# The centring of a layer norm in VectorE's three-operand form, and the transposed maxima of eight heads in another PSUM bank

## The chip, the cores and the metric

One core of a Trainium2 chip. The time is the device time of one execution in microseconds (us), the median of several runs. The engines are TensorE (PE; PEld is its loading of weights), VectorE (DVE), ScalarE (ACT), GpSimd (POOL) and the queue of SyncE (SP), which issues DMAs. SBUF is the memory that all of them work in, and PSUM, 8 banks of 512 float32 per partition, is where PE writes and where DVE and ACT read.

## What is computed

A layer of a transformer for 32 batches of 112 rows by 256, with a context of 375 rows by 256 for each batch: cross attention with 16 heads of depth 16, then a mixture of 8 experts of which each row takes one.

```python
def attention(v, k, q, mask, ...):
    qh = _split_heads(q @ wq_w + wq_b, b, sq)
    kh = _split_heads(k @ wk_w + wk_b, b, sk)
    vh = _split_heads(v @ wv_w + wv_b, b, sk)
    logits = einsum('bhqd,bhkd->bhqk', qh, kh) / sqrt(DEPTH) + mask * NEG_BIG
    attn = softmax(logits, axis=-1)
    ...
x = x + attention(ctx, ctx, _layernorm(x), mask, ...)
x = x + experts(_layernorm(x), ...)
```

`_layernorm` subtracts a row's mean and divides by its standard deviation. The experts' part scales the rows again, takes logits of 8 experts, and computes one expert for each row.

## The kernel before

The kernel is written engine by engine: each engine has its own program, and the programs meet at semaphores. So the order on each engine is the order in which its lines are written, and a waiting instruction holds everything behind it on its engine. There are two stages. The attention stage runs to about 590 us, with one step for each batch; the expert stage follows.

A step works on several batches at once: `st.batch(0)` is the batch whose scores are made, `st.batch(-1)` the next one, whose keys and queries are projected, `st.batch(1)` the one before, whose softmax and product with the values run, and `st.batch(2)` and `st.batch(3)` those whose attention output is projected and whose second layer norm is finished. `st.exists(lag)` leaves out what doesn't exist at either end. The first steps are written out, the middle ones stand in loops of two. From batch 16 on (`DIRECT`) POOL puts its split of the experts' second weights elsewhere; this divides the stage into an earlier and a later half.

The scores are made in four quads of four heads. For each quad PE writes four matmuls into the four banks of `shared_bank` (`scores`, L1251); the first two of these banks also serve as `proj_bank`. DVE takes, bank by bank, the row maximum of each head (`row_maxima`, L1738: one instruction that reads the bank, and one that reads out the accumulator and raises `max_ready`). Between two quads PE uses the same banks for other work: projections of keys, values and queries, and transpositions. `bank_free(st, quad, r)` is its wait for the maximum of bank r of that quad. The softmax is then computed from transposed scores, into which the maxima go as an added row: `transpose_maxima(st, 0, 0)` (L1266) transposes the maxima of the first eight heads, which the quads 0 and 1 gave, ACT copies them to SBUF (`copy_maxima`, L971), and SP moves them (L559).

On PE the third quad goes: `scores(st, 2)`, two chunks of transposed scores, `transpose_maxima(st, 0, 0)`, `project_queries` (L1359, L1362), `project_attention` (L1387), a chunk of transposed scores, `values(st, 1, 2)`, `scores(st, 3)`. The queries are written to `proj_bank[0]`, and the transposed maxima to columns 256 to 367 of the same bank. So PE waits for the first maximum of the third quad, and ACT copies the maxima only when the queries are written: PE must not write a bank that ACT reads. The query chain then goes on with ACT's split of the queries in a high half (`queries_high`, L995), DVE's low half (`queries_low`, L1690), DVE's part of the experts' logits (`gate_of_x`, L1699), the residual and the logits (`add_residual`, L1764, L1769), and `scores(st, 3)` waits for these.

`centre` (L1746) is DVE's last part of the second layer norm of `st.batch(3)`. It stands after the maxima of the second quad and ahead of `keys_low` (L1682), the low half of the next batch's keys, for which `scores(st, 2)` waits. It reads 112 rows of 256 float32 in SBUF, subtracts the mean `mv2[:, 0:1]` and multiplies by the factor `ln2`, both one number for each partition. POOL's `split_w2` (L710, L711, L713) runs at about the same time.

Of the kernel before, what the change touches and what calls it, by code (L numbers as in the profile page):

```python
# [5 lines left out]
ALU = mybir.AluOpType  # L6
# [10 lines left out]
B, T, D = 32, 112, 256  # L17
S, CHUNKS = 375, 3
# [5 lines left out]
HPT = H // DT  # L24
# [16 lines left out]
GROUPS = ((0, 0), (0, 1), (1, 0))  # L41
MAX_ROW = 32 * len(GROUPS)
MAX_SCALE = 32768.0
MAX_AT = 256
PAIRS = P // (2 * DH)
SCALE_K, SCALE_Q, SCALE_V = 64.0, 64.0, 64.0
SCALE_SCORES = SCALE_K * SCALE_Q
# [130 lines left out]
def build(nc, x, ctx, mask, wq, bq, wk, bk, wv, bv, wo, bo, rms_w, gate_w, w1, b1, w2, b2, out):  # L178
# [10 lines left out]
    with ExitStack() as stack:  # L189
# [3 lines left out]
        def sem(name):  # L193
            return stack.enter_context(nc.semaphore(name))
# [7 lines left out]
        def carve(which, parts, *shape):  # L202
            n = 1
            for d in shape:
                n *= d
            n += n % 2
            if which == "a" and used["a"] + n > arena_a.shape[1]:
                which = "b"
            at = used[which]
            used[which] += n  # L210
            arena = arena_a if which == "a" else arena_b
            assert used[which] <= arena.shape[1], (which, used)
            n = 1
            for d in shape:
                n *= d
            flat = arena[0:parts, at:at + n]
            if len(shape) == 1:
                return flat
            names = "abcd"[:len(shape)]
            return flat.rearrange(f"p ({' '.join(names)}) -> p {' '.join(names)}",  # L220
                                  **{k: v for k, v in zip(names, shape)})
# [52 lines left out]
        row_tile = [carve("a", T, 2 * D) for _ in range(2)]  # L274
# [41 lines left out]
        mv2 = carve("b", T, 2)  # L316
        var2 = carve("b", T, 1)
        ln2 = carve("b", T, 1)
# [64 lines left out]
        scoreT_bank = [ps[:, c, :] for c in range(CHUNKS)]  # L383
        shared_bank = [ps[:, CHUNKS + r, :] for r in range(QUAD)]
        proj_bank = shared_bank[0:2]
        tail_bank = shared_bank[2]
        max_bank = [proj_bank[0][0:HPT, MAX_AT:MAX_AT + T], scoreT_bank[CHUNKS - 1][0:HPT, 0:T]]
        out_bank = ps[:, 7, :]
        rank_bank, count_bank, token_bank = ps[:, 0, :], ps[:, 1, :], ps[:, 2, :]

# [52 lines left out]
        queries_ready = sem("queries_ready")  # L443
# [28 lines left out]
        centred_ready = sem("centred_ready")  # L472
# [446 lines left out]
        def _(act):  # L919
# [38 lines left out]
            def exponentials(st, quad, chunks):  # L958
                b = st.batch(1)

                wait_count(act, pv_done, QUADS * b + quad - 1)
                for c in chunks:
                    n, u = ROWS[c], CHUNKS * quad + c
                    act.wait_ge(scoresT_ready, UNITS * b + u + 1)
                    nc.scalar.activation(probsT[u % PROB_BUFFERS][0:n], scoreT_bank[c][0:n, 0:QUAD * T], ACT.Exp,  # L965
                                         scale=1.0 / SCALE_SCORES).then_inc(probs_ready, 1)

            def copy_maxima(st, lag, j):

                act.wait_ge(maxT_ready[j], st.batch(lag) + 1)  # L970
                nc.scalar.activation(max_rows[j], max_bank[j], ACT.Copy, scale=1.0 / MAX_SCALE).then_inc(max_copied[j], 1)  # L971
# [10 lines left out]
            def keys_high(b, par, j, bank=proj_bank[0]):  # L982

                act.wait_ge(keys_ready, DT * b + j + 1)
                wait_count(act, k_spilled, 16 * (b - 1) if not isinstance(b, int) or b > 1 else 0)
                wait_count(act, scores_ready, QUADS * (b - 1) if not isinstance(b, int) or b > 1 else 0)
                nc.scalar.activation(k_parts[par][:, 0, j, 0:S], bank[:, 0:S], ACT.Identity,  # L987
                                     bias=bk_sb[:, j:j + 1]).then_inc(k_high_ready, 1)
# [15 lines left out]
            def copy_values(b, par, c):  # L1004

                act.wait_ge(values_ready, CHUNKS * b + c + 1)

                wait_count(act, pv_done, QUADS * (b - 1) if not isinstance(b, int) or b > 1 else 0)
                bank, n = (proj_bank[1] if c < CHUNKS - 1 else proj_bank[0]), ROWS[c]
                nc.scalar.activation(v_aug[par][0:n, c, :, 0:DH],  # L1010
                                     bank[0:n, (c % 2) * D:(c % 2 + 1) * D].rearrange("p (h d) -> p h d", h=H),
                                     ACT.Copy, scale=1.0 / SCALE_V).then_inc(values_copied, 1)

            def copy_heads(st):
                b = st.batch(2)
                act.wait_ge(pv_done, QUADS * (b + 1))
                wait_count(act, heads_ready, b)
                nc.scalar.activation(oT, out_bank[:, 0:4 * T].rearrange("p (g t) -> p g t", g=4),
                                     ACT.Copy).then_inc(out_copied, 1)
# [19 lines left out]
            def step(st):  # L1039

                if st.exists(2):
                    copy_heads(st)
                if st.exists(1):
                    exponentials(st, 0, (0,))
                    copy_maxima(st, 1, 1)
                    exponentials(st, 0, (1,))
                if st.exists(-1):
                    keys_high(st.batch(-1), st.parity(-1), 0)
                if st.exists(1):
                    exponentials(st, 0, (2,))  # L1050
                if st.exists(0):
                    copy_values(st.batch(0), st.parity(0), 0)

                if st.exists(1):
                    exponentials(st, 1, (0,))
                    exponentials(st, 1, (1, 2))
                if st.exists(-1):
                    keys_high(st.batch(-1), st.parity(-1), 1)
                if st.exists(2):
                    copy_attention(st)  # L1060
                if st.exists(0):
                    copy_values(st.batch(0), st.parity(0), 1)

                if st.exists(-2):
                    context_high(st.batch(-2), st.parity(-2), st.half(-2), 0)
                if st.exists(3):
                    copy_factor(st)

                if st.exists(1):
                    exponentials(st, 2, (0,))  # L1070
                    exponentials(st, 2, (1, 2))
                if st.exists(-1):
                    act.wait_ge(queries_ready, st.batch(-1) + 1)
                if st.exists(0):
                    copy_maxima(st, 0, 0)
                if st.exists(-1):
                    queries_high(st.batch(-1))
                if st.exists(-2):
                    normalize_queries(st.batch(-2), st.parity(-2))

                if st.exists(1):
                    exponentials(st, 3, (0,))
                    exponentials(st, 3, (1, 2))
                if st.exists(0):
                    copy_values(st.batch(0), st.parity(0), 2)
                if st.exists(-2):
                    copy_queries_in(st.batch(-2))
                if st.exists(-2):
                    context_high(st.batch(-2), st.parity(-2), st.half(-2), 1)
# [62 lines left out]
        def _(pe):  # L1152
# [54 lines left out]
            def bank_free(st, quad, r):  # L1207

                if st.exists(0):
                    pe.wait_ge(max_ready, H * st.batch(0) + QUAD * quad + r + 1)  # L1210
# [44 lines left out]
            def transpose_maxima(st, lag, j):  # L1255
                b = st.batch(lag)
                if j == 0:

                    bank_free(st, 2, 0)
                else:  # L1260

                    pe.wait_ge(max_ready, H * (b + 1))
                    if not st.in_loop and b == 0:
                        pe.wait_ge(b1_copied, 1)
                    wait_count(pe, probs_ready, UNITS * b)
                pe.transpose(max_bank[j], maxima[:, HPT * j:HPT * (j + 1)], ident[0:T, 0:T]).then_inc(maxT_ready[j], 1)  # L1266
# [332 lines left out]
        def _(dve):  # L1599
# [143 lines left out]
            def centre(st):  # L1743
                b, par = st.batch(3), st.parity(3)
                dve.wait_ge(ln2_rstd, b + 1)
                nc.vector.tensor_scalar(row_tile[par][:, 0:D], row_tile[par][:, D:], mv2[:, 0:1], ln2, ALU.subtract,  # L1746
                                        ALU.mult).then_inc(centred_ready, 1)

            def divide_heads(st):
                b = st.batch(2)  # L1750
# [89 lines left out]
            def over_experts(ap):  # L1840
# [33 lines left out]
                                                in1=double_ends[:, 1], op0=ALU.add, op1=ALU.add))  # L1874
            link(nc.vector.scalar_tensor_tensor(out=shift_e, in0=bounds[:, 0, 0], scalar=float(P), in1=shift_base,
                                                op0=ALU.mult, op1=ALU.subtract))
# [19 lines left out]
            for c in range(B // PLACED):  # L1896
# [9 lines left out]
                                                op0=ALU.add, op1=ALU.add))  # L1906
            assert done[0] == R_GATHER, done
            link(nc.vector.scalar_tensor_tensor(out=single_end[0:1], in0=double_ends[0:1, 1], scalar=-1.0 / P,
                                                in1=bounds[0:1, 1, 0], op0=ALU.mult, op1=ALU.add))
# [98 lines left out]
```

## Time and profile before

| | |
|---|---|
| median of 3 runs | 817.28 us (817.12 to 819.26) |
| the profiled execution, its own time | 819.78 us |
| its span, from the first to the last instruction | 817.9 us |
| mean granted TensorE clock | 0.971 |
| PE busy | 757.6 us (93%) |
| DVE busy | 565.0 us (69%) |
| POOL busy | 567.3 us (69%) |
| ACT busy | 446.2 us (55%) |

The span is what the rows are placed in; the time of an execution has a little more around it. A busy share is a mean over both stages. Where an engine stands idle, the rows say for how long and, if that can be told, which engine's instruction ended the wait; "issue" means that nothing in the profile shows a reason.

### The profile page before, as it was taken

To read this page: it belongs to the slowest core of one execution; us is meant where nothing else is said; L and a number is where in the kernel's file an instruction comes from. 1 tells how busy PE (TensorE), PEld (TensorE's weight loads), DVE (VectorE), ACT (ScalarE), POOL (GpSimd) and SP (SyncE) were. 2 spreads that over 40 slices of the span, in tenths; PEclk is the share of its full clock that TensorE was granted. 3 is DMA by queue.
4 is the path that set the end of the run, shared out by engine and by line. 5 is a ranking of instruction groups with operands and counts; after the bars stand their busy time and mean duration, and the time that the engine had idled before them with its cause. 6 is when DMAs were issued, how large, how long until landed. Compare 5 with 4: busy or idle time off the path is not lost. (4 is left out here: it accounts for less than half of the span.)

```text
span 817.9 us, 27670 instructions
## 1 busy us (share of the span) xinstructions
PE 757.6 (93%) x8232; PEld 525.9 (64%) x8233; DVE 565.0 (69%) x1821; ACT 446.2 (55%) x1096; POOL 567.3 (69%) x779
## 2 busy tenths in 40 slices
PE   5799999999999999999999999998419999999995
PEld 4466666666666666666666666665218777777773
DVE  4556777777777777777777777775466777777664
ACT  3266766666666666666666666665304333333241
POOL 3867777777677776677767777665527777777661
PEclk9889999999999999999999999999759999999999
DMA  5556565666556666567665676543162223222220
GB/s 166 167 146 189 160 176 155 178 183 190 155 160 177 188 179 181 172 187 201 188 188 165 190 193 200 166 143 97 47 232 71 84 87 84 81 83 88 72 75 13
DMA packets 99526, 119.78 MB, mean 146 GB/s; under 512 B 13989, under 2 KB 89679, under 8 KB 98960
## 3 DMA queue, kind: packets, MB, share of 16 engines
q1 hardware_dynamic: 92480, 105.96, 45.5%
q0 software_dynamic: 6160, 12.88, 5.3%
q8 instruction: 27, 0.44, 0.2%
q10 hardware_dynamic: 832, 0.27, 0.2%
q14 instruction: 27, 0.22, 0.1%
HBM read 83.81 MB, written 36.06 MB: 147 GB/s over the span
## 5 line engine op out<-in xcount | busy, mean ns | idle before, releaser
L965 ACT ACTIVATE arena_b<-ps 128x448 f32<-128x448 f32 (+1 forms) x320 | 165.8, 539 | 102.0 <-PE ps L1292 98.5
L1738 DVE CUSTOM_DVE_ANT_0 arena_w<-ps,arena_w 112x375 bf16<-112x375 f32 x256 | 140.5, 549 | 105.1 <-PE ps L1251 88.8
L1738 DVE CUSTOM_DVE_ANT_0 arena_b<-ps,arena_w 112x375 bf16<-112x375 f32 x256 | 139.9, 546 | 0.2
L1287 PE MATMUL ps<-arena_w 112*128 112x448 bf16 x384 | 137.5, 358 | 0.7 <-ACT arena_b L971 0.7
L1292 PE MATMUL ps<-arena_b 97*128 97x224 f16 x768 | 137.4, 260 | 0.0
L1137 ACT ACTIVATE arena_b<-ps,b_sb 128x256 f32<-128x256 f32 (+1 forms) x168 | 63.0, 437 | 122.4 <-PE ps L1536 122.4
L722 POOL TENSOR_TENSOR arena_w<-arena_w 128x448 f16<-128x448 f16 x64 | 65.4, 1042 | 65.5 <-ACT arena_w L995 65.3
L1536 PE MATMUL ps<-arena_b,w_parts 128*128 128x256 f16 (+1 forms) x1008 | 103.2, 256 | 1.7 <-DVE arena_b L1937 1.6
L1292 PEld LDWEIGHTS ps<-arena_b 97*128 97x128 f16 x768 | 75.8, 99 | 42.8 <-issue 0.8
L1536 PEld LDWEIGHTS ps<-arena_b,w_parts 128*128 x1008 | 86.9, 97 | 15.1 <-issue 2.2
L728 POOL TENSOR_TENSOR arena_b<-arena_b 128x512 f16<-128x512 f32 x64 | 55.8, 872 | 53.6 <-ACT arena_b L979 53.6
L1559 PE MATMUL ps<-arena_w,arena_b 128*128 x280 | 92.1, 379 | 0.0
L1308 PE MATMUL ps<-arena_b 128*17 128x112 f32 (+1 forms) x2560 | 86.8, 261 | 0.0
L1338 PE MATMUL ps<-arena_w,arena_b 128*128 128x256 f16 x576 | 80.6, 277 | 1.1 <-DVE arena_b L1738 1.1
L1324 PE MATMUL ps<-arena_b,arena_w 128*128 128x375 f16 x384 | 75.9, 336 | 0.8 <-DVE arena_b L1738 0.8
L1562 PE MATMUL ps<-arena_w,arena_b 128*128 x280 | 76.3, 273 | 0.0
L1308 PEld LDWEIGHTS ps<-arena_b 128*17 128x17 f32 (+1 forms) x2560 | 53.7, 97 | 22.9 <-issue 17.7
L1338 PEld LDWEIGHTS ps<-arena_w,arena_b 128*128 128x128 f16 x576 | 54.3, 99 | 14.3 <-DVE arena_b L1738 8.2
L881 POOL DMA_INDIRECT arena_b<-centred_rows,arena_b x35 | 36.4, 1039 | 33.0 <-DVE arena_b L1912 16.7
L1251 PE MATMUL ps<-arena_b,arena_w 32*112 32x375 f16 x512 | 48.4, 366 | 9.3 <-DVE gate_logits L1699 1.6
L987 ACT ACTIVATE arena_b<-ps,arena_w 128x375 f16<-128x375 f32 x64 | 36.8, 576 | 36.5 <-PE ps L1324 36.5
L1287 PEld LDWEIGHTS ps<-arena_w 112*128 112x128 bf16 x384 | 37.2, 97 | 27.7 <-issue 19.9
(209 smaller groups left out, 1458.6 us busy)
## 6 DMA issues: line engine op xcount, KB each, us to landing
arena_b<-k_spill SPq DMA_DIRECT2D x96, 192.0 KB, 3.4
arena_b<-in_L_ffn_W SPq DMA_DIRECT2D x64, 256.0 KB, 3.7
k_spill<-arena_b SPq DMA_DIRECT2D x32, 384.0 KB, 2.6
arena_b<-in_ctx SPq DMA_DIRECT2D x32, 375.0 KB, 3.4
arena_b<-q_spill SPq DMA_DIRECT2D x96, 112.0 KB, 3.7
arena_w<-in_x SPq DMA_DIRECT2D x64, 112.0 KB, 3.4
q_spill<-arena_w SPq DMA_DIRECT2D x32, 224.0 KB, 2.0
w_spill<-arena_b SPq DMA_DIRECT2D x16, 256.0 KB, 2.5
```

Of the source, the lines that this page charges most:

```text
L722: pool.tensor_tensor(q_parts[par][:, part], q_split[:, part].unsqueeze(2).to_broadcast([P, DT, 2, T]), rows, ALU.mult).then_inc(q_parts_re ...
L965: nc.scalar.activation(probsT[u % PROB_BUFFERS][0:n], scoreT_bank[c][0:n, 0:QUAD * T], ACT.Exp, scale=1.0 / SCALE_SCORES).then_inc(probs_r ...
L1137: last = nc.scalar.activation(h_act[g % H_BANKS][:, i * n:(i + 1) * n], ps[:, 1 + g % H_BANKS, i * n:(i + 1) * n], ACT.Silu, bias=b1_sb[:, ...
L1287: pe.matmul(scoreT_bank[c][:, 0:QUAD * T], mask_parts[:, c * P:(c + 1) * P], spread_ident.rearrange("p h t -> p (h t)"), start=True, stop= ...
L1292: mm = pe.matmul(scoreT_bank[c][:, 2 * i * T:2 * (i + 1) * T].rearrange("p (a t) -> p a t", a=2), k_stack[par][0:MAX_ROW + 1, r, quad // 2 ...
L1308: mm = pe.matmul(out_bank[32 * r:32 * r + VW, quad * T:(quad + 1) * T], v_aug[par][0:n, c, QUAD * quad + r, :], probsT[u % PROB_BUFFERS][0 ...
L1324: mm = pe.matmul(bank[:, 0:S], wk_parts[:, w_part, k, j * P:(j + 1) * P], ctx_parts[par][:, c_part, k, 0:S], start=k == 0 and n == 0, stop ...
L1338: mm = pe.matmul(bank[:, (c % 2) * D:(c % 2 + 1) * D], ctx_parts[par][:, c_part, k, c * P:(c + 1) * P], wv_parts[:, w_part, k, :], start=k ...
L1536: mm = pe.matmul(ps[:, 1 + g % H_BANKS, c * n:(c + 1) * n], w1_parts[:, w_part, bass.ds(e, 1), k, f * P:(f + 1) * P].rearrange("p o f -> p ...
L1559: pe.matmul(ps[:, 5 + t % 2, :].rearrange("p (s d) -> p s d", s=2), hidden_high, w2_parts[:, bass.ds(e, 1), f // 2, :, f % 2, :].rearrange ...
L1562: mm = pe.matmul(ps[:, 5 + t % 2, D:2 * D], hidden_low, w2_parts[:, bass.ds(e, 1), f // 2, 0, f % 2, :].rearrange("p o d -> p (o d)"), sta ...
L1738: nc.vector.tensor_tensor_reduce(out=masked_scores[r % 2], in0=shared_bank[r][0:T, 0:S], in1=mask_bias, scale=-1.0, scalar=3.4e38, op0=ALU ...
```

## The change

Two edits. `centre` becomes a `scalar_tensor_tensor`: the mean stays a scalar of each partition, and the factor becomes the third operand, a tensor in SBUF that is spread over the 256 columns with a step of zero. And the transposed maxima of the first eight heads go to the first columns of `proj_bank[1]`, the bank beside that of the queries; so `transpose_maxima` waits for the second maximum of the third quad in place of the first, and ACT's wait for the queries ahead of the copy is taken out.

```diff
-MAX_AT = 256
...
-        max_bank = [proj_bank[0][0:HPT, MAX_AT:MAX_AT + T], scoreT_bank[CHUNKS - 1][0:HPT, 0:T]]
+        max_bank = [proj_bank[1][0:HPT, 0:T], scoreT_bank[CHUNKS - 1][0:HPT, 0:T]]
...
                     exponentials(st, 2, (1, 2))
-                if st.exists(-1):
-                    act.wait_ge(queries_ready, st.batch(-1) + 1)
                 if st.exists(0):
                     copy_maxima(st, 0, 0)
...
                 b = st.batch(lag)
                 if j == 0:
 
-                    bank_free(st, 2, 0)
+                    bank_free(st, 2, 1)
                 else:
...
             def centre(st):
                 b, par = st.batch(3), st.parity(3)
                 dve.wait_ge(ln2_rstd, b + 1)
-                nc.vector.tensor_scalar(row_tile[par][:, 0:D], row_tile[par][:, D:], mv2[:, 0:1], ln2, ALU.subtract,
-                                        ALU.mult).then_inc(centred_ready, 1)
+                nc.vector.scalar_tensor_tensor(
+                    out=row_tile[par][:, 0:D], in0=row_tile[par][:, D:], scalar=mv2[:, 0:1],
+                    in1=ln2.to_broadcast([T, D]), op0=ALU.subtract, op1=ALU.mult).then_inc(centred_ready, 1)
```

No instruction changes its place in the queue of its engine. On ACT the waits change, here in the loop's step, from the last exponentials of the third quad to the normalised input (the line numbers after the change are lower by one or three). Before:

```order
L965 ACTIVATE arena_w<-ps 119x448 [waits scoresT_ready]
L1073 REGISTER_ALU
L971 ACTIVATE arena_b<-ps 8x112 [waits maxT_ready0,queries_ready]
L995 ACTIVATE arena_w<-ps,arena_w 128x112 [waits q_parts_ready,queries_ready]
L995 ACTIVATE arena_w<-ps,arena_w 128x112
L1001 REGISTER_ALU [waits xnT_ready]
L1002 ACTIVATE arena_w<-arena_w,arena_b 112x256 [waits shift_ready]
```

And now:

```order
L964 ACTIVATE arena_w<-ps 119x448 [waits scoresT_ready]
L970 ACTIVATE arena_b<-ps 8x112 [waits maxT_ready0]
L991 REGISTER_ALU
L994 ACTIVATE arena_w<-ps,arena_w 128x112 [waits q_parts_ready,queries_ready]
L994 ACTIVATE arena_w<-ps,arena_w 128x112
L1000 REGISTER_ALU [waits xnT_ready]
L1001 ACTIVATE arena_w<-arena_w,arena_b 112x256 [waits shift_ready]
```

The copy of the maxima (8x112) waits for their transposition alone; the first instruction that waits for the queries is the split of the queries behind it.

## Rows read from the trace of the kernel before

**Rows 1.** The page, part 1: busy time, share of the span, instructions.

```profile
PE 757.6 (93%) x8232; PEld 525.9 (64%) x8233; DVE 565.0 (69%) x1821; ACT 446.2 (55%) x1096; POOL 567.3 (69%) x779
```

**Rows 2.** Line L1738, who waited for it: us in all, times.

```profile
  PEld ps L1266: 7.0, 32
```

**Rows 3.** Timeline of PE's loads: start, us, line, tile, [idle before <-releaser].

```profile
305.46 0.14 PEld L1251 LDWEIGHTS ps<-arena_b,arena_w 32*112 32x112 f16 x4 [0.41 <-issue]
...
306.65 0.08 PEld L1266 LDWEIGHTS ps<-ident,arena_b 112*8 112x8 f32 x1 [0.19 <-DVE arena_b L1738]
...
310.32 0.14 PEld L1251 LDWEIGHTS ps<-arena_b,arena_w 32*112 32x112 f16 x4 [0.34 <-issue]
```

**Rows 4.** Timeline of DVE in the same step.

```profile
306.51 0.08 DVE L1738 DVE_READ_ACCUMULATOR2_ANT arena_b<- 112x1 f32 x1
...
306.98 0.08 DVE L1738 DVE_READ_ACCUMULATOR2_ANT arena_b<- 112x1 f32 x1
...
308.97 0.58 DVE L1690 SCALAR_TENSOR_TENSOR arena_w<-ps,arena_w 128x112 f16<-128x112 f32 x2 [0.97 <-ACT arena_w L995]
...
309.92 0.16 DVE L1769 TENSOR_TENSOR gate_logits<-ps,gate_logits 112x8 f32 x1
```

**Rows 5.** Timeline of ACT in the same step.

```profile
308.21 0.25 ACT L971 ACTIVATE arena_b<-ps 8x112 f16<-8x112 f32 x1 [0.86 <-PE ps L1362]
308.37 0.56 ACT L995 ACTIVATE arena_w<-ps,arena_w 128x112 f16<-128x112 f32 x2
```

**Rows 6.** Timeline of all engines around a centring of the earlier half.

```profile
286.51 0.41 DVE L1746 TENSOR_SCALAR arena_w<-arena_w,arena_b 112x256 f32<-112x256 f32 x1
286.62 1.24 POOL L713 TENSOR_TENSOR arena_w<-arena_b,arena_w 128x512 f32 x1 [0.18 <-POOL arena_w L711]
...
287.02 0.61 DVE L1682 SCALAR_TENSOR_TENSOR arena_b<-ps,arena_w,arena_b 128x375 f16<-128x375 f32 x1
...
288.27 0.13 PEld L1251 LDWEIGHTS ps<-arena_b,arena_w 32*112 32x112 f16 x4 [0.18 <-issue]
```

**Rows 7.** Timeline of all engines around a centring of the later half.

```profile
303.49 1.27 DVE L1746 TENSOR_SCALAR arena_w<-arena_w,arena_b 112x256 f32<-112x256 f32 x1
303.52 1.09 POOL L713 TENSOR_TENSOR arena_b<-arena_b 128x512 f16<-128x512 f32 x1
...
304.68 0.60 DVE L1682 SCALAR_TENSOR_TENSOR arena_b<-ps,arena_w,arena_b 128x375 f16<-128x375 f32 x1
```

**Rows 8.** Timeline of PE's loads: the third quad's scores of four other steps.

```profile
84.90 0.16 PEld L1251 LDWEIGHTS ps<-arena_b,arena_w 32*112 32x112 f16 x4 [0.24 <-issue]
...
494.07 0.14 PEld L1251 LDWEIGHTS ps<-arena_b,arena_w 32*112 32x112 f16 x4 [0.39 <-issue]
...
511.14 0.14 PEld L1251 LDWEIGHTS ps<-arena_b,arena_w 32*112 32x112 f16 x4 [0.29 <-issue]
...
528.04 0.16 PEld L1251 LDWEIGHTS ps<-arena_b,arena_w 32*112 32x112 f16 x4 [0.24 <-issue]
```

**Rows 9.** Groups of DVE's instructions by shape: busy us, mean ns | idle before.

```profile
L1952 DVE SCALAR_TENSOR_TENSOR arena_b<-arena_b 128x512 f16<-128x512 f32 x70 | 49.2, 702 | 2.4
...
L1949 DVE TENSOR_SCALAR arena_b<-arena_b 128x512 f16<-128x512 f32 x70 | 31.8, 454 | 29.5 <-ACT arena_b L1137 28.6 <-issue 0.2
...
L1973 DVE SCALAR_TENSOR_TENSOR arena_b<-arena_b 128x256 f32<-128x256 f32 x35 | 17.2, 491 | 1.2
L1963 DVE SCALAR_TENSOR_TENSOR arena_b<-ps,arena_b 128x256 f32<-128x256 f32 x35 | 14.9, 425 | 27.4 <-PE ps L1562 27.4
```

**Rows 10.** Timeline after the last step (DVE, POOL), and line L746: ns min/median/max.

```profile
585.50 0.61 DVE L1847 TENSOR_TENSOR arena_b<-gate_logits,arena_b 112x256 bf16<-112x256 f32 x1
...
585.55 0.92 POOL L746 TENSOR_TENSOR arena_b<-arena_b,arena_w 112x1 f32<-112x1 f32 x1
...
L746 POOL TENSOR_TENSOR arena_b<-arena_b,arena_w x32: 548/548/918, 73.9 to 585.6; 112x1 f32<-112x1 f32 x32
```

**Rows 11.** The chain that ended last, after the steps: start, us, what.

```profile
587.42 0.59 DVE arena_w L1746
```

## The prediction

> **What bounds the kernel now.** I read the page first. TensorE (PE) is busy for 757.6 of 817.9 us, the other engines for far less [rows 1]. Such a share does not say which engine decides a given moment, so the next views are the waits and then one step of the attention stage, instruction by instruction. 32 batches pass through that stage, one per step. It is a ring: PE makes scores, VectorE (DVE) takes row maxima from the banks, PE may write a bank only when its maximum has been taken, and so on. The waits show where PE stands still for DVE: the load of the transposed maxima (L1266) waits 32 times, once a batch, for a row maximum of L1738, 7.0 us together [rows 2]. So a microsecond that PE loses at one of these places is lost to the step, unless a later place of the same step was going to wait anyway. This is the question for the change.
>
> One step shows two such places. L1266 loads at 306.65. The accumulator read of the first row maximum of that quad starts at 306.51 and takes 0.08, so it ends at 306.59, 0.06 before the load; the next row maximum's read starts at 306.98 and ends at 307.06 [rows 3, 4]. The scores of the last quad start at 310.32 after a gap of 0.34 [rows 3], while the same load after the same kind of work has a gap of 0.18 where nothing holds it [rows 6]. The 0.16 above that is a wait for the chain through the queries: queries projected, ACT's copy of the maxima at 308.21, ACT's split of the queries at 308.37 [rows 5], DVE's low halves at 308.97, and DVE's L1769, which ends at 309.92 + 0.16 = 310.08 [rows 4].
>
> **The bank of the maxima.** L1266 now writes the bank beside, so it waits for the second row maximum of the quad. It will load 0.06 after 307.06, at 307.12: **0.47 later**, which is the distance of the two accumulator reads [rows 3, 4]. Behind it in PE's queue stand the query projection, the attention projection, the third quad's values and then the last scores, so all of these move by 0.47. DVE itself is not held, and goes on to its third and fourth maximum.
>
> In exchange ACT no longer waits for the queries before it copies the maxima. Today this copy stands at the head of the query chain: it starts at 308.21, and the split of the queries follows 0.16 later [rows 5]. Then the copy falls between the last exponential and the queries, where ACT idles now for 0.86 [rows 5], and the split starts as soon as the queries are there. The query chain therefore moves by 0.47 - 0.16 = 0.31. PE, for its part, could start the last scores at 310.32 - 0.16 = 310.16 today if only its own gap counted; 0.47 later is 310.63, and the chain gives 310.32 + 0.31 = 310.63. Both say the same: **+0.31 a step**. The maxima of the last quad, the third chunk of values and the next batch's scores follow that point and wait for nothing that comes from elsewhere at a fixed time, so the loss is passed on. 31 steps project queries: 31 x 0.31 = 9.6. The last step projects none, has no query chain to win back from, and pays 0.47. Sum **+10.1 us**. The copy reaches the sync queue (SP) earlier, and the transfer of the maxima with it; nobody waits for that transfer, so this is worth nothing. The bounds of the step's price are 0.31 by the above and 0.47, if the gap of 0.34 before the last scores is not a wait at all.
>
> **The centring.** The present form takes 0.41 where it has its way and 1.27 where it does not [rows 6, 7]. In the earlier half of the stage it starts ahead of GpSimd's (POOL's) L713, here by 0.11, and is through at once; then the scores of the third quad have the plain gap of 0.18 [rows 6]. In the later half its lead over L713 is 0.03 here, and it ends at 304.76, 0.15 after L713's end at 304.61: it was shut out for the whole of that instruction [rows 7]. Then the keys' low halves (L1682) run until 305.28 and the scores of the third quad start at 305.46 after a gap of 0.41 [rows 3, 7]. This costs 0.41 - 0.18 = 0.23 a step, and only there. Twelve steps have it, the last at 494.07 with 0.39; three more have a part of it, at 84.90, 511.14 and 528.04, with 0.24, 0.29 and 0.24 [rows 8].
>
> The three-operand form on as wide a row, both inputs in SBUF and one pointer scalar, takes 0.49 in the expert stage [rows 9]. The form itself is thus 0.08 slower than 0.41. In the earlier half this is free: the scores of the third quad start at 288.27, and L1682 ended at 287.63 [rows 6]. What matters is whether POOL shuts it out too. The trace of before has no such pair in the attention stage. In the routing stage it has one the other way round: a DVE operation with two SBUF inputs (L1847, 0.61) started 0.05 ahead of POOL's L746, which then took 0.92 in place of 0.548 [rows 10]. So such a form takes part in the shutting-out, and the bounds are these. If it gets in first: 0.49, and 12 x 0.22 + 0.11 + 2 x 0.06 = 2.9, so **-2.9 us**. If POOL still gets in first, it waits for L713's end and then passes one element at a time where the present form passes two (512 elements: 0.70 against 0.45, so 0.25 apart, and about 0.13 for 256 [rows 9]): 15 such steps x 0.13 = +2.0 us.
>
> I take the first, by a narrow margin. The present form lost with a lead of 0.03 and won with one of 0.11 [rows 6, 7]. The waiting form ended only 0.15 after L713, too short for passing 256 elements (0.13 or more, above) and reading two pointer scalars (0.12, below), so it had read its scalars before it was shut out; it reaches for the port only after that. The new form reads one scalar in place of two, and a scalar costs 0.06 (0.49 with one against 0.43 without [rows 9]). So it reaches for the port 0.06 earlier, as the present form would with a lead of 0.09: between the two, nearer to the one that won.
>
> The Trainium skill (SBUF — State Buffer, section "Who interferes with whom") says that a DVE instruction with two SBUF inputs contends with a GpSimd instruction that reads SBUF, that the one which issues first has the shared ports for its whole length, and that the other is blocked completely. By that rule the three-operand form escapes nothing, and where POOL stays first the sum is +12.2 in place of the forecast. The pair in the routing stage agrees with blocking (0.92 against 0.548 [rows 10]); "first" can't mean the recorded start, by which DVE was ahead by 0.03 and was shut out [rows 7].
>
> After the steps one centring stands on the chain that ended last, at 587.42 with 0.59 [rows 11]; the new form makes it up to 0.13 longer: +0.1.
>
> **Sum.** 10.1 - 2.9 + 0.1 = **+7.3 us**. The profiled execution took 819.78, so it would take 827.1. It lies 2.5 above the median of the runs, 817.28, and I forecast the median: **824.6 us**.
>
> **The rivals.**
> *The centring is still shut out* (the edit doesn't do what its form suggests). For it: the pair of rows 10 and POOL's unchanged place 0.03 behind it; against it: the scalar read less. 10.1 + 2.0 + 0.1 = +12.2, that is **829.5 us**. A mix of both, some steps won and some lost, lies between.
> *Nothing is given back at the last scores.* If the gap of 0.34 is PE's own, all 32 steps pay 0.47 = 15.0; 15.0 - 2.9 + 0.1 = +12.2, again **829.5 us**; with the centring shut out as well 834.4. Against it: the same load after the same work has 0.18 elsewhere.
> *The longer wait is hidden, and the change is faster.* If PE came to L1266 later than the second maximum anyway, the new wait would cost nothing, and ACT's copy out of the query chain would give 0.16 in 31 steps: -5.0 - 2.9 + 0.1 = -7.8, that is **809.5 us**. PE would have to come 0.47 later than it does; the sign turns where it comes 0.22 later, since 31 x (0.31 - 0.22) = 2.8 is what the centring gives. For it speaks only that ends of matmuls are modelled; against it, that the load of L1266 waited for DVE in all 32 cases [rows 2] and stands 0.06 after the first maximum.
>
> **The numbers.** A measurement of this kernel tells about 0.3% (2.5 us) from no change, so "same" is 814.8 to 819.7. Chances: the forecast 0.52; centring shut out 0.20; nothing given back 0.10, and both of these 0.05; the wait hidden fully 0.06 (faster), or by about half 0.04 (same); another slack that takes up most of the 0.31, 0.03 (same). So faster 0.06, same 0.07, slower 0.87. The range runs from 821.0, 3.6 below the forecast for a smaller price of the step (0.20 in place of 0.31 in 31 steps), to 830.5, which takes in the two rivals at 829.5; some 0.18 lies outside.
>
> **What would show it.** Right: L1266's load 0.06 after the second accumulator read of its quad; ACT's copy of the maxima before the end of the query projection, the split of the queries as its own first instruction after it; the gap before the last quad's scores down to 0.18 or so; steps of the earlier half longer by 0.31; the centring at 0.49 in the later half, and the gap of the third quad's scores at 0.18 there. A centring of 1.40 in the later half and a gap above 0.5 would show the first rival. Wrong altogether would be a load of L1266 that waits for nothing, or steps of the earlier half no longer than now.

## The result

The changed kernel takes **832.38 us** (median of 4 runs, 831.23 to 833.97), the kernel before in the same comparison 817.72 (817.12 to 819.26). The ratio is 1.0168 with a 95% interval of 1.0154 to 1.0183: slower by 14.7 us, where 7.3 were forecast, and above the end of the range (830.5). The direction was right, the size was half of what came.

The profiled execution took 833.97 us, its span is 832.1. The page, part 1, of the kernel after (busy time, share, instructions):

```profile
span 832.1 us, 27663 instructions
...
PE 759.6 (91%) x8232; PEld 525.0 (63%) x8233; DVE 566.2 (68%) x1821; ACT 450.1 (54%) x1096; POOL 569.7 (68%) x779
```

Beside [rows 1] the counts are the same and PE is busy for 2.0 us more in a span that is 14.2 longer. So the loss is time in which PE stands. The waits name the place: line L1735 (the row maxima, L1738 before) and who waited for it, us in all and times:

```profile
  PEld ps L1263: 22.0, 32
```

7.0 [rows 2] have become 22.0, by 15.0 us, which is 32 x 0.47. The longer wait is there in full, and hardly anything is won back. (All lines of the attention stage have moved: the transposed maxima are L1263 for L1266, the queries L1356 for L1359, the scores L1248 for L1251, the centring L1743 for L1746, POOL's L713 is L712.)

One looped step of the kernel after, PE's loads (start, us, line, tile, idle before and its releaser):

```profile
310.36 0.14 PEld L1248 LDWEIGHTS ps<-arena_b,arena_w 32*112 32x112 f16 x4 [0.54 <-issue]
...
312.02 0.08 PEld L1263 LDWEIGHTS ps<-ident,arena_b 112*8 112x8 f32 x1 [0.66 <-DVE arena_b L1735]
...
312.19 0.97 PEld L1356 LDWEIGHTS ps<-arena_w 128*128 128x128 f32 x8
...
315.67 0.14 PEld L1248 LDWEIGHTS ps<-arena_b,arena_w 32*112 32x112 f16 x4 [0.22 <-issue]
```

The same step on DVE, then on ACT:

```profile
311.88 0.08 DVE L1735 DVE_READ_ACCUMULATOR2_ANT arena_b<- 112x1 f32 x1
...
314.31 0.57 DVE L1687 SCALAR_TENSOR_TENSOR arena_w<-ps,arena_w 128x112 f16<-128x112 f32 x2 [1.41 <-ACT arena_w L994]
```

```profile
312.32 0.25 ACT L970 ACTIVATE arena_b<-ps 8x112 f16<-8x112 f32 x1
...
313.68 0.60 ACT L994 ACTIVATE arena_w<-ps,arena_w 128x112 f16<-128x112 f32 x2 [1.11 <-PE ps L1359]
```

The second row maximum's read ends at 311.88 + 0.08 = 311.96, and the transposition loads at 312.02, 0.06 behind it, as forecast. ACT's copy of the maxima (312.32) is out of the query chain, as forecast. The gap ahead of the last scores fell from 0.34 [rows 3] to 0.22. But from the load of the transposition to that of the last scores it is 315.67 - 312.02 = 3.65, and before it was 310.32 - 306.65 = 3.67 [rows 3]: 0.02 came back, not 0.16. The reason is visible one row above: the queries load 0.17 behind the transposition. In the kernel before that was 0.07; PE's loads in a looped step of its earlier half:

```profile
204.83 0.08 PEld L1266 LDWEIGHTS ps<-ident,arena_b 112*8 112x8 f32 x1 [0.20 <-DVE arena_b L1738]
204.90 0.97 PEld L1359 LDWEIGHTS ps<-arena_w 128*128 128x128 f32 x8
```

In the steps that are written out ahead of and behind the loop, 0.07 is still there after the change; PE's loads of one such step of the kernel after:

```profile
51.81 0.08 PEld L1263 LDWEIGHTS ps<-ident,arena_b 112*8 112x8 f32 x1 [0.65 <-DVE arena_b L1735]
51.88 0.97 PEld L1356 LDWEIGHTS ps<-arena_w 128*128 128x128 f32 x8
```

What stands in those 0.10 is a register instruction. In the order of PE's instructions in the looped step, before and after:

```
before:  L1210 REGISTER_ALU
         L1266 MATMUL ps<-ident,arena_b 8x112 [waits max_ready]
         L1359 MATMUL ps<-arena_w 128x112 [waits xnT_copied,k_low_ready,max_ready]
after:   L1207 REGISTER_ALU
         L1263 MATMUL ps<-ident,arena_b 8x112 [waits max_ready]
         L1207 REGISTER_ALU
         L1356 MATMUL ps<-arena_w 128x112 [waits xnT_copied,k_low_ready,max_ready]
```

Before, the transposition and the queries both waited for the first maximum of the third quad, one value, worked out once from the loop's counter. Now they wait for the second and for the first, two values, and the other one is worked out between them. Where the steps are written out, the values are constants.

From centring to centring a step of the earlier half took 16.89 and 16.98 in turn; it takes 17.33 and 17.42, so +0.44. In the later half it was 17.12 and 17.18, and it is 17.70 and 17.75, so +0.57: 0.13 more, from the centring. DVE and POOL of the kernel after, the first step of the later half and the one step in which the centring got in first:

```profile
308.25 1.40 DVE L1743 SCALAR_TENSOR_TENSOR arena_w<-arena_w,arena_b 112x256 f32<-112x256 f32 x1
308.29 1.09 POOL L712 TENSOR_TENSOR arena_b<-arena_b 128x512 f16<-128x512 f32 x1
...
343.69 0.48 DVE L1743 SCALAR_TENSOR_TENSOR arena_w<-arena_w,arena_b 112x256 f32<-112x256 f32 x1
343.74 1.37 POOL L712 TENSOR_TENSOR arena_b<-arena_b 128x512 f16<-128x512 f32 x1
```

At 308.25 it started 0.04 ahead of POOL and was shut out until POOL's end (309.38), then took another 0.27; it was 0.15 in the old form [rows 7]. The third quad's scores behind it waited 0.54 (first row of PE's loads above) where they waited 0.41 [rows 3]. Of the 12 steps in which the old form was shut out, the new one is shut out in 11.

The account: 24 looped steps x 0.44 = 10.6, and seven written-out steps that project queries x 0.34 = 2.4 (0.47 less 0.13, by which their last scores stand nearer to the transposition, 3.57 for 3.70), together 13.0. The last step, which projects no queries, pays nothing. PE's loads of the transposition and of the attention projection in it, before and after:

```profile
562.31 0.08 PEld L1266 LDWEIGHTS ps<-ident,arena_b 112*8 112x8 f32 x1 [0.18 <-DVE arena_b L1738]
563.24 0.72 PEld L1387 LDWEIGHTS ps<-arena_w,arena_b 128*112 128x112 f32 x4 [0.85 <-DVE arena_b L1738]
```

```profile
575.47 0.08 PEld L1263 LDWEIGHTS ps<-ident,arena_b 112*8 112x8 f32 x1 [0.65 <-DVE arena_b L1735]
575.93 0.72 PEld L1384 LDWEIGHTS ps<-arena_w,arena_b 128*112 128x112 f32 x4 [0.38 <-DVE arena_b L1735]
```

With no queries between the two, PE comes to the attention projection early and waits there for the third maximum. The later transposition only shortens this wait, from 0.85 to 0.38, so all of its 0.47 is taken up. The centring: eleven shut-out steps by some 0.13 more, the same at the three places of 84.90, 511.14 and 528.04 [rows 8], less 0.24 for the step that got in: 14 x 0.13 - 0.24 = +1.6; and the centring at the very end, 0.72 for 0.59 [rows 11]: +0.1. Sum 14.7, and 14.7 is what was measured. The trace bears it out: from the first to the last centring it is 13.7 longer (504.33 before, 517.98 after), which is the sum less the three steps ahead of the first centring, 3 x 0.34.

### The profile page after: what moved, and what is told of

Its sections match the earlier page's. It is cut to its first block and busy times, and to the rows that moved or that the text cites. A ratio compares the mean times of both kernels' runs of the same rounds, so it can differ in the third digit from the quotient of the medians.

```text
span 832.1 us, 27663 instructions
## 1 busy us (share of the span) xinstructions
PE 759.6 (91%) x8232; PEld 525.0 (63%) x8233; DVE 566.2 (68%) x1821; ACT 450.1 (54%) x1096; POOL 569.7 (68%) x779
## 5 line engine op out<-in xcount | busy, mean ns | idle before, releaser
L1735 DVE CUSTOM_DVE_ANT_0 arena_w<-ps,arena_w 112x375 bf16<-112x375 f32 x256 | 140.3, 548 | 104.7 <-PE ps L1248 88.8
L1735 DVE CUSTOM_DVE_ANT_0 arena_b<-ps,arena_w 112x375 bf16<-112x375 f32 x256 | 139.6, 545 | 0.2
L1248 PE MATMUL ps<-arena_b,arena_w 32*112 32x375 f16 x512 | 48.2, 365 | 7.8 <-issue 3.5
```

Of the source, the lines that this page charges most:

```text
L1735: nc.vector.tensor_tensor_reduce(out=masked_scores[r % 2], in0=shared_bank[r][0:T, 0:S], in1=mask_bias, scale=-1.0, scalar=3.4e38, op0=ALU ...
```

## The experiments

The theory after the result: the centring is a small part; the bank's edit costs some 13 us, of which a register instruction on PE is 2.4. (The expectations still have 0.47 for the last step, and so 13.4 for the bank and 32 steps for the wait.) The rivals: that the three-operand form costs more than its steps show, and that the 0.10 behind the transposition comes from the other bank and not from the wait's value. Each kernel was timed against the kernel before; the median of that was 818.04 us (17 runs) beside the first four and 817.57 (17 runs) beside the second four.

**The bank alone** (`bank_only`): the changed kernel with the old centring.

```diff
-                nc.vector.scalar_tensor_tensor(
-                    out=row_tile[par][:, 0:D], in0=row_tile[par][:, D:], scalar=mv2[:, 0:1],
-                    in1=ln2.to_broadcast([T, D]), op0=ALU.subtract, op1=ALU.mult).then_inc(centred_ready, 1)
+                nc.vector.tensor_scalar(row_tile[par][:, 0:D], row_tile[par][:, D:], mv2[:, 0:1], ln2, ALU.subtract,
+                                        ALU.mult).then_inc(centred_ready, 1)
```

> The edit of the maxima's bank alone, the centring as before. Theory: of the 14.7 us, this edit makes nearly all. L1266's load comes 0.47 later, and between it and the query projection PE has one more register instruction in the looped steps (the two waits for row maxima now differ), 0.10; the query chain gives back 0.13. So +0.44 in each of 24 looped steps, +0.34 in 7 written-out ones, +0.47 in the last: 13.4 us, about 831, the steps of the earlier half 17.40 to 17.45 apart, those of the later half 0.44 above before, and the centring there at 1.27. Rival: the bank edit costs the forecast's +10.1 (828), and the rest of the loss belongs to the centring.

Measured: 831.46 us (830.86 to 831.80), ratio 1.0162 (1.0145 to 1.0178), +13.4. The looped steps take 17.34 and 17.41, the queries load 0.17 behind the transposition. So nearly the whole loss is the bank's. PE's loads of one looped step:

```profile
207.03 0.08 PEld L1263 LDWEIGHTS ps<-ident,arena_b 112*8 112x8 f32 x1 [0.67 <-DVE arena_b L1735]
...
207.20 0.97 PEld L1356 LDWEIGHTS ps<-arena_w 128*128 128x128 f32 x8
...
210.68 0.14 PEld L1248 LDWEIGHTS ps<-arena_b,arena_w 32*112 32x112 f16 x4 [0.22 <-issue]
```

**The bank without the second value** (`bank_same_wait`): the same, and the queries wait for the second maximum too, which has been reached by then.

```diff
             def project_queries(st):
                 b = st.batch(-1)
-                bank_free(st, 2, 0)
+                bank_free(st, 2, 1)
```

> As the bank edit alone, but the query projection waits for the second maximum too, as the transposition ahead of it does, so that no register instruction stands between them; nothing else differs, and this wait is over by then. Theory: the load of the query projection's first weights comes 0.07 after L1266's in place of 0.17, the looped steps are 0.10 shorter than in bank_only: 24 x 0.10 = 2.4 us less, +11.0 against before, about 828.7. Rival: the 0.10 comes from PE having stood idle for 0.4 ahead of the transposition; then it stays at 0.17 and the time is that of bank_only.

Measured: 827.80 us (827.15 to 829.55), ratio 1.0124 (1.0106 to 1.0142). PE's loads of the same step:

```profile
205.51 0.08 PEld L1263 LDWEIGHTS ps<-ident,arena_b 112*8 112x8 f32 x1 [0.67 <-DVE arena_b L1735]
205.59 0.97 PEld L1356 LDWEIGHTS ps<-arena_w 128*128 128x128 f32 x8
...
209.07 0.14 PEld L1248 LDWEIGHTS ps<-arena_b,arena_w 32*112 32x112 f16 x4 [0.22 <-issue]
```

The register instruction is gone from between the two, the distance is 0.07 to 0.08 again, the last scores come 3.56 behind the transposition in place of 3.65, and a step takes 17.23 and 17.31. The bank is the same, so what costs the 0.10 is that the loop must work out a second value; where the steps are written out the two values differ too, and the distance is 0.07 (51.81 and 51.88 above). From the first to the last centring the trace is 1.9 shorter (516.23 to 514.30); of the 3.7 between the medians the rest lies outside the steps, and no run says why.

**The wait without the bank** (`wait_only`): the kernel before, with both waits on the second maximum. The maxima stay in the queries' bank, and ACT still waits for the queries ahead of its copy.

```diff
                 if j == 0:
 
-                    bank_free(st, 2, 0)
+                    bank_free(st, 2, 1)
...
             def project_queries(st):
                 b = st.batch(-1)
-                bank_free(st, 2, 0)
+                bank_free(st, 2, 1)
```

> The kernel before with the longer wait alone: transposition and query projection wait for the second maximum of the third quad (no register instruction between them), the maxima stay in the queries' bank and ACT still waits for the queries ahead of its copy. Theory: with the copy at the head of the query chain nothing is given back, because the last scores wait for that chain and not for PE's own arrival: 32 x 0.47 = +15.0 us, about 832.7, the gap before the last scores still 0.34. Rival: PE's gap gives the 0.16 back without ACT's help, +10.1 us, 827.8, a gap of 0.18.

Measured: 832.71 us (831.14 to 833.71), ratio 1.0170 (1.0152 to 1.0189). PE's loads of one step:

```profile
207.16 0.08 PEld L1266 LDWEIGHTS ps<-ident,arena_b 112*8 112x8 f32 x1 [0.67 <-DVE arena_b L1738]
207.23 0.97 PEld L1359 LDWEIGHTS ps<-arena_w 128*128 128x128 f32 x8
...
210.84 0.14 PEld L1251 LDWEIGHTS ps<-arena_b,arena_w 32*112 32x112 f16 x4 [0.35 <-issue]
```

The steps take 17.36 and 17.45: +0.47, all of the distance between the two maxima; 31 steps of it are 14.6 (the last step pays nothing here either), and +14.7 was measured. The gap ahead of the last scores stays at 0.35, so it is a wait for the query chain, which moves along with the queries; it is no slack. Beside `bank_same_wait` this prices the second bank: 0.13 a step (17.36 against 17.23), some 4 us by the steps and 4.9 by the medians. 0.16 was forecast. The 0.03 that lack stand in ACT's row of the kernel after: the split of the queries, now its first instruction after an idle stretch of 1.11, takes 0.60 where it took 0.56 [rows 5]. That the idle stretch is the cause was not tried.

**The centring alone** (`centre_only`): the kernel before, with the three-operand form.

```diff
-                nc.vector.tensor_scalar(row_tile[par][:, 0:D], row_tile[par][:, D:], mv2[:, 0:1], ln2, ALU.subtract,
-                                        ALU.mult).then_inc(centred_ready, 1)
+                nc.vector.scalar_tensor_tensor(
+                    out=row_tile[par][:, 0:D], in0=row_tile[par][:, D:], scalar=mv2[:, 0:1],
+                    in1=ln2.to_broadcast([T, D]), op0=ALU.subtract, op1=ALU.mult).then_inc(centred_ready, 1)
```

> The centring's three-operand form alone, the bank as before. Theory: still shut out by L713 in the later half, 1.40 in place of 1.27; 15 steps x 0.13 = +2.0 us, about 819.7, the third quad's scores with gaps of 0.53 there. Rival (the forecast's choice): it gets in first by its one scalar less, 0.48 and gaps of 0.18, -2.9 us, about 814.8. A third: with the bank as before the race falls otherwise than in the changed kernel, some steps won and some lost.

Measured: 817.87 us (12 runs, 816.44 to 820.23), ratio 0.9997 (0.9985 to 1.0010): no change. Two steps in a row of the later half, DVE and POOL, and the scores behind each:

```profile
319.51 1.40 DVE L1746 SCALAR_TENSOR_TENSOR arena_w<-arena_w,arena_b 112x256 f32<-112x256 f32 x1
319.54 1.09 POOL L713 TENSOR_TENSOR arena_b<-arena_b 128x512 f16<-128x512 f32 x1
...
336.83 0.48 DVE L1746 SCALAR_TENSOR_TENSOR arena_w<-arena_w,arena_b 112x256 f32<-112x256 f32 x1
336.90 1.36 POOL L713 TENSOR_TENSOR arena_b<-arena_b 128x512 f16<-128x512 f32 x1
```

```profile
321.62 0.14 PEld L1251 LDWEIGHTS ps<-arena_b,arena_w 32*112 32x112 f16 x4 [0.54 <-issue]
...
338.58 0.13 PEld L1251 LDWEIGHTS ps<-arena_b,arena_w 32*112 32x112 f16 x4 [0.18 <-issue]
```

The form wins every other step: six of the twelve with a lead of 0.05 to 0.07 (0.48, gap 0.18), and it loses six with a lead of 0.02 or 0.03 (1.40, gap 0.54). A step won gives 0.23, a step lost costs 0.13, so twelve steps give 6 x 0.23 - 6 x 0.13 = 0.6, and the three partly covered ones (0.15 each) and the centring at the end (0.13) take that away again. Neither the -2.9 nor the +2.0 of the prediction came: this is the mix that it put between them.

**No scalar at all** (`no_pointer`): `centre_only` with a constant 0 in the scalar's place, so that the kernel leaves out the subtraction of the mean.

```diff
-                    out=row_tile[par][:, 0:D], in0=row_tile[par][:, D:], scalar=mv2[:, 0:1],
+                    out=row_tile[par][:, 0:D], in0=row_tile[par][:, D:], scalar=0.0,
```

> As centre_only, but the three-operand form takes a constant 0 in place of the mean: it leaves out the subtraction of the mean, and reads no scalar of the partitions at all. Theory: the centring reaches for the port after it has read its scalars. With two scalars it lost with leads over L713 up to 0.07 and won from 0.11, with one it lost up to 0.04 and won from 0.05; so with none it wins from about -0.01, which is nearly every step of the later half: 0.43 each, gaps of the third quad's scores at 0.18, -2.9 us against before, about 815. Rival: the shift between the two forms comes from the form and not from the scalars; then the steps split as in centre_only, 6 or 7 lost at 1.35 to 1.40, and the time is that of before.

Measured: 816.08 us (12 runs, 814.51 to 817.88), ratio 0.9980 (0.9969 to 0.9991), -1.5. Two of its steps, DVE and POOL:

```profile
318.21 0.42 DVE L1746 SCALAR_TENSOR_TENSOR arena_w<-arena_w,arena_b 112x256 f32<-112x256 f32 x1
318.23 1.35 POOL L713 TENSOR_TENSOR arena_b<-arena_b 128x512 f16<-128x512 f32 x1
...
504.44 1.09 POOL L713 TENSOR_TENSOR arena_b<-arena_b 128x512 f16<-128x512 f32 x1
504.51 1.29 DVE L1746 SCALAR_TENSOR_TENSOR arena_w<-arena_w,arena_b 112x256 f32<-112x256 f32 x1
```

All twelve steps that the old form lost are won, with leads from 0.01 to 0.05; the steps of the later half take 16.89 and 16.97, as those of the earlier half. Only where POOL's recorded start is first (80.73, 504.51 and 521.60, by 0.01, 0.07 and 0.01) is L713 still ahead and the centring shut out. So the steps promise less than -2.9: these three lose some 0.14 each, as in `centre_only`, and the centring at the end loses 0.13. From the first to the last centring the trace is 2.1 shorter than that of before (502.23 for 504.33); the median says 1.5, with an interval that reaches from 0.7 to 2.5.

**Out of the race** (`centre_behind`): the kernel before, old form, the centring behind the keys' low halves in DVE's queue.

```diff
-                if st.exists(3) and (st.in_loop or st.base != B + 2):
-                    centre(st)
                 if st.exists(-1):
                     keys_low(st.batch(-1), st.parity(-1), 1)
+                if st.exists(3) and (st.in_loop or st.base != B + 2):
+                    centre(st)
```

> The kernel before with the centring behind the keys' low halves in DVE's order; nothing else. Theory: being shut out costs only because the keys' low halves stand behind it; now the centring falls where DVE waits for the third quad's scores (0.76 idle in the later half). The gap of these scores is 0.18 in every step, whether the centring takes 0.41 or waits for L713: -2.9 us, about 815, steps of the later half 16.9 to 17.0 apart. Rival: the centring, shut out until L713 ends, makes the third quad's maxima late instead, and the loss stays.

Measured: 814.01 us (813.14 to 815.21), ratio 0.9954 (0.9939 to 0.9969), -3.6. POOL, DVE and PE's loads, in one step of the later half:

```profile
301.55 1.09 POOL L713 TENSOR_TENSOR arena_b<-arena_b 128x512 f16<-128x512 f32 x1
...
302.02 0.61 DVE L1682 SCALAR_TENSOR_TENSOR arena_b<-ps,arena_w,arena_b 128x375 f16<-128x375 f32 x1 [0.43 <-ACT arena_b L987]
...
302.55 0.93 DVE L1746 TENSOR_SCALAR arena_w<-arena_w,arena_b 112x256 f32<-112x256 f32 x1
...
302.59 0.73 POOL L737 TENSOR_TENSOR arena_w<-arena_w 112x256 f32<-112x256 f32 x1
...
303.26 0.13 PEld L1251 LDWEIGHTS ps<-arena_b,arena_w 32*112 32x112 f16 x4 [0.18 <-issue]
...
303.84 0.55 DVE L1738 CUSTOM_DVE_ANT_0 arena_w<-ps,arena_w 112x375 bf16<-112x375 f32 x1 [0.37 <-PE ps L1251]
```

The low halves no longer queue behind the centring, so the scores have 0.18 in every step. In four of the twelve steps the centring is shut out even so, now by POOL's next instruction: here it starts 0.04 ahead of L737, takes 0.93 and ends 0.16 after L737's end (303.48 and 303.32). DVE is still idle for 0.37 before the next row maximum: a delay of the same kind, at a place where DVE has time.

**Queries first** (`queries_first`): the bank of the changed kernel and the old centring; on PE the queries go ahead of the transposition, on ACT the split of the queries ahead of the copy, and the transposition waits for the third maximum, which is there by then.

```diff
                 if st.exists(-1):
                     queries_high(st.batch(-1))
+                if st.exists(0):
+                    copy_maxima(st, 0, 0)
...
-                    bank_free(st, 2, 1)
+                    bank_free(st, 2, 2)
...
-                if st.exists(0):
-                    transpose_maxima(st, 0, 0)
                 if st.exists(-1):
                     project_queries(st)
+                if st.exists(0):
+                    transpose_maxima(st, 0, 0)
```

> The changed kernel's bank with the old centring, but PE projects the queries ahead of the transposition of the maxima, and ACT splits the queries ahead of copying them; the transposition waits for the third maximum of the quad, as the attention projection behind it does. Theory: the second bank costs 0.47 only because the transposition stood ahead of the query projection. Now the query projection starts with the first maximum, the transposition's 0.07 to 0.10 and the copy's 0.13 to 0.16 leave the query chain, and the gap before the last scores falls from 0.34 to 0.20: -0.13 in 31 steps, -4.0 us, about 814. Rival: the last scores then wait for the copy of the maxima (max_copied), which comes later than before, and nothing is won.

Measured: 811.90 us (811.53 to 814.75), ratio 0.9932 (0.9917 to 0.9948), -5.7. The steps of the earlier half take 16.69 and 16.79, so -0.20 where -0.13 was expected: the query chain is rid of ACT's copy (the 0.13 of above), and the transposition no longer stands 0.07 ahead of the queries, which the expectation names but leaves out of its sum. One centring of the earlier half (115.39, lead 0.06) was shut out, with 1.29.

**Both** (`both`): `queries_first` with the centring moved as in `centre_behind`.

> queries_first and centre_behind together. Theory: the two gaps lie in different places of the step and add up: -2.9 - 4.0 = -6.9 us, about 811. Rival: with one gap closed the other opens, and the sum is that of one alone.

Measured: **809.68 us** (808.59 to 811.52), ratio 0.9901 (0.9885 to 0.9917), -7.9: faster than both kernels. The steps take 16.70 and 16.77 in both halves. PE's loads and ACT of one step:

```profile
302.67 0.97 PEld L1356 LDWEIGHTS ps<-arena_w 128*128 128x128 f32 x8 [0.20 <-DVE arena_b L1735]
...
303.88 0.16 PEld L1263 LDWEIGHTS ps<-ident,arena_b 112*8 112x8 f32 x1
...
306.15 0.14 PEld L1248 LDWEIGHTS ps<-arena_b,arena_w 32*112 32x112 f16 x4 [0.20 <-issue]
```

```profile
304.16 0.60 ACT L994 ACTIVATE arena_w<-ps,arena_w 128x112 f16<-128x112 f32 x2 [0.80 <-PE ps L1359]
304.65 0.24 ACT L970 ACTIVATE arena_b<-ps 8x112 f16<-8x112 f32 x1
```

The queries wait for the first maximum alone (0.20, where the transposition waited 0.19 [rows 3]), and the transposition follows without a wait. So the second bank is worth having (0.13 a step by `wait_only` beside `bank_same_wait`; the new order without it was not run); what cost the time was that its longer wait stood at the head of PE's queue.

## Why the prediction was wrong

**The transposition loads 0.47 later.** Right: 0.06 behind the second accumulator read, 15.0 us more of waiting in 32 steps, and +0.47 a step where nothing else changes (`wait_only`).

**"In exchange" 0.16 comes back, so +0.31 a step, +10.1.** This term failed; it measured +0.44 in 24 looped steps, +0.34 in seven written out and nothing in the last, 13.0. Two parts were missing. The register instruction between transposition and queries, 0.10 in a looped step, is shown by `bank_same_wait`, which takes it away and nothing else. The description of the change had looked at ACT's order alone; in PE's the instruction stood to be read. And ACT's split, though it starts as early as forecast, takes 0.04 longer than before, which leaves 0.13 for 0.16 (`wait_only` beside `bank_same_wait`). The 0.47 of the last step was wrong the other way: a wait for the third maximum took it up, which the prediction had not looked for. The rival in which nothing is given back came nearest for the looped steps (0.44 against 0.47), but for another reason than its own: the gap of 0.34 was indeed a wait, and the time that it gave back was spent again one instruction after the transposition.

**The centring gets in first, -2.9.** This step failed too: in the changed kernel it is shut out in 11 of 12 steps, and costs +1.6. Its reason fits the runs but is not shown in full: in one form, a scalar less lets the centring win from a shorter lead (`no_pointer` beside `centre_only`), as it would if it reached for the shared port after reading its scalars; between the old form and the new one the operation changed as well as the number of scalars. The price of a scalar stands, though the two rows that it was read from differ also in what they read, PSUM or SBUF [rows 9]: the same operation takes 0.48 with one and 0.42 without. The point of decision was mis-sized. I had only a loss at a lead of 0.03 and a win at 0.11 for two scalars, and took an equivalent lead of 0.09 for a win; and the lead of 0.03 was that of one step, where the twelve of the kernel before have 0.01 to 0.05. Over all runs two scalars lost at up to 0.07 and won from 0.10; one lost at up to 0.04 and won from 0.05; none won from 0.01 and lost at -0.01. So the point shifts by 0.02 to 0.06 from two scalars to one and by 0.03 to 0.06 from one to none, and the leads of the changed kernel, 0.01 to 0.05, lie below it but once. In `centre_only` they lie on both sides. Why its leads are some 0.02 longer in every other step than those of the changed kernel is not settled.

**The cost when shut out, 0.13 a step; the end of the program, +0.1.** Both right: 1.40 was given for a shut-out centring and 1.40 came, with a gap above 0.5; 0.59 became 0.72.

**The rivals.** Each alone gave 829.5, and both came near together, which was put at 834.4 with a chance of 0.05. The faster one had no ground: the wait was hidden in the last step alone. The lower end of the range was set 3.6 below the forecast for 31 x 0.11, which is 3.4.

The Trainium skill (SBUF — State Buffer, section "Who interferes with whom") says that a DVE instruction with two SBUF inputs contends with GpSimd's reads, that whichever issues first has the shared ports for the whole instruction, and that the other blocks fully. The traces agree on both sides of it: 1.40 for 0.48 when the centring lost, 1.36 for 1.09 in POOL's instruction when it won. The recorded start is not the "first" of this rule, though: two scalars needed a lead of 0.10 (won) where 0.07 lost.

## What to carry to other kernels

A bank or a buffer that removes one wait can bring a longer one; price that by its distance, and by all that is queued behind the waiting instruction, and first ask whether the waiting instruction can go behind the one that is in a hurry (0.47 lost became 0.20 won here). Two waits in a loop with different counts of one semaphore cost an instruction here that works out the second count; where it stands on the bounding engine, give both waits the same count if the later one has been reached anyway. An operation that loses a port to another engine is better moved to where its own engine idles than made to start a few hundredths earlier.

## What the runs showed of the hardware

- One register instruction on PE between two matmuls, ahead of a wait, put 0.10 us on the path (0.17 against 0.07 from load to load); without the instruction it was 0.07, whether the two waits had the same value or not.
- Between DVE and POOL the recorded starts alone do not tell who gets the port: DVE needed a lead of 0.10 with two scalars from SBUF (0.07 lost), of 0.05 with one in the three-operand form (0.04 lost), and of 0.01 with none in that form (-0.01 lost).
- A scalar that is read from SBUF costs this operation 0.06 us (0.48 with one, 0.42 without).
- A shut-out centring ended 0.15 after POOL in its two-scalar form and 0.27 after it in the three-operand form, with one scalar (308.25) as with none (504.51).
